# A mixture-of-experts tail rebuilt around one spread of the routing weights, with the engines' orders permuted

### Which function is being tuned?

```python
x = _layernorm(x + mamba2_two_layers(x))     # 2 x 1024 tokens, width 128
x = _layernorm(x + ternary_ffn(x))           # 128 -> 512 -> 128
x = _layernorm(x + rwkv_attention(x))        # 16 heads of 64
x = _layernorm(x + moe(x))                   # the stage that the change rebuilds

def moe(x):                                  # E = 16 experts of I = 64 units, top 4 within 2 of 4 groups
    scores = sigmoid(x @ gate_weight.T)
    chosen = top_4_of_the_2_best_groups(scores + e_bias)
    weight = where(chosen, scores, 0)
    combine = weight / (weight.sum(-1, keepdims=True) + 1e-20)
    g = einsum('th,eih->tei', x, gate_proj)
    u = einsum('th,eih->tei', x, up_proj)
    expert_out = einsum('tei,ehi->teh', silu(g) * u, down_proj)
    return einsum('teh,te->th', expert_out, combine)
```

### What does the change do?

The units are interleaved: row r of a block of 128 belongs to expert r modulo 16, so that all eight blocks need the same spread of the weights. Routing writes the weights of a token 8 times side by side (128 columns), and one transpose for each 128 tokens gives the spread in PSUM. The division by the sum of the weights moves behind the down products, into the sum with the residual. VectorE multiplies gate and up, reading up from its PSUM bank, between the steps of the routing; ScalarE's copies and GpSimd's products go, and so do the selection matrix and the split of the weights. Weighing takes two blocks in one instruction. The calls of all five engines stand in another order for the whole program, and the warm-up matmuls are now single ones of 128 columns, at many more places. What is computed is the same.

```diff
@@ TensorE
-            def stay_warm(n, bank, chunks=0):
+            def stay_warm(bank, chunks=0):
                 at(pe, L_ready, chunks)
-                for _ in range(n):
-                    mm(bank[:, 0:2 * P], ones, cst[:, 0:2, :], start=True, stop=True)
+                mm(bank[:, 0:P], ones, ident, start=True, stop=True)
 
             def route_in():
                 for c in range(NOWN):
                     pe.wait_ge(x3_ready, c + 1)
                     last = turn(p_x3T[:, c * Q:(c + 1) * Q], x3[:, c, :], ident)
                 last.then_inc(x3T_full, 1)
+                for _ in range(3):
+                    stay_warm(flat4(p_diff), G)
                 pe.wait_ge(x3T_ready, 1)
...
-            def comb_turn():
...
-            def comb_spread(j):
...
-                mm(pair_c[j % 4], sel_r[:, j * P:(j + 1) * P], combT[:, :], start=True, stop=True).then_inc(c_full, 1)
+            def spread():
+                pe.wait_ge(w_ready, 1)
+                pe.wait_ge(x3T_ready, 1)
+                for c in range(NOWN):
+                    last = turn(p_c[:, c * Q:(c + 1) * Q], w_[:, c, :, :].rearrange("p i e -> p (i e)"), ident)
+                last.then_inc(c_full, 1)
 
             def experts_out(j):
-                pe.wait_ge(c_read, j + 1)
+                pe.wait_ge(c_read, j // 2 + 1)
...
             warm_up()
             turn_in(0)
+            stay_warm(p_out)
+            stay_warm(p_out)
+            stay_warm(p_out)
+            stay_warm(p_out)
             project_dt(0)
             project_x(0, 0)
+            stay_warm(p_out)
             project_x(0, 2)
...
             route_in()
+            stay_warm(flat4(p_diff), G)
+            stay_warm(flat4(p_diff), G)
             experts_in(0)
...
-            stay_warm(2, flat4(p_diff))
             experts_in(5)
+            stay_warm(flat4(p_diff), G)
             experts_in(6)
+            stay_warm(flat4(p_diff), G)
+            spread()
             experts_in(7)
-            comb_turn()
-            comb_spread(0)
-            comb_spread(1)
-            comb_spread(2)
-            comb_spread(3)
             experts_out(0)
             experts_out(1)
-            comb_spread(4)
-            comb_spread(5)
             experts_out(2)
...
@@ ScalarE
-            for j in range(NPR):
-                act.wait_ge(g_full, j + 1)
-                f(sg[j], pair_a[j % 2], ACT.Silu).then_inc(g_read, 1)
-                act.wait_ge(u_full, j + 1)
-                f(up[j], pair_b[j % 2], ACT.Copy).then_inc(u_read, 1)
-            act.wait_ge(combT_full, 1)
-            act.wait_ge(combT_set, 1)
-            f(combT[0:NE, :], p_combT[0:NE, :], ACT.Copy).then_inc(chi_ready, 1)
+            def gate(j):
+                act.wait_ge(g_full, j + 1)
+                f(sg[j], pair_a[j % 2], ACT.Silu).then_inc(g_read, 1)
@@ GpSimd
-            def gate_up(j):
-                pool.wait_ge(g_read, j + 1)
-                pool.wait_ge(u_read, j + 1)
-                v.tensor_tensor(gu[j], sg[j], up[j], ALU.mult).then_inc(gu_ready, 1)
@@ VectorE
-                v.tensor_tensor(w_[:, :, :], sc[:, :, :], chosen[:, :, :], ALU.mult).then_inc(chain, 1)
...
-                v.tensor_tensor(comb[:, :, 0:NE], w_[:, :, :], rden[:, :].unsqueeze(2).broadcast_to([P, NOWN, NE]), ALU.mult).then_inc(comb_ready, 1)
-            def low_weights():
-                dve.wait_ge(chi_ready, 1)
-                v.tensor_tensor(combT[LO:, :], p_combT[0:NE, :], combT[0:NE, :].bitcast(F32), ALU.subtract).then_inc(combT_ready, 1)
+                wide = lambda x: x[:, :, :].unsqueeze(2).broadcast_to([P, NOWN, P // NE, NE])
+                v.tensor_tensor(w_[:, :, :, :], wide(sc), wide(chosen), ALU.mult).then_inc(w_ready, 1)
+            def route_sum():
+                dve.wait_ge(w_ready, 1)
+                v.tensor_reduce(den_e[:, :], w_[:, :, 0, :], AX.X, ALU.add).then_inc(rden_ready, 1)
...
+                v.reciprocal(rden[:, :], den_e[:, :]).then_inc(rden_ready, 1)
+            def gate_up(j):
+                dve.wait_ge(g_read, j + 1)
+                dve.wait_ge(u_full, j + 1)
+                v.tensor_tensor(gu[:, j, :], sg[j], pair_b[j % 2], ALU.mult).then_inc(u_read, 1)
             def weigh(j):
-                dve.wait_ge(gu_ready, j + 1)
-                dve.wait_ge(c_full, j + 1)
-                v.tensor_tensor(gu[j], gu[j], pair_c[j % 4], ALU.mult).then_inc(c_read, 1)
+                dve.wait_ge(u_read, 2 * j + 2)
+                dve.wait_ge(c_full, 1)
+                v.tensor_tensor(gu[:, 2 * j:2 * j + 2, :], gu[:, 2 * j:2 * j + 2, :], p_c.unsqueeze(1).broadcast_to([P, 2, OWN]), ALU.mult)\
+                    .then_inc(c_read, 1)
+            def last_sum(c):
+                dve.wait_ge(moe_step, NPR)
+                dve.wait_ge(rden_ready, 3)
+                v.scalar_tensor_tensor(s4[:, c, :], p_moe[:, c, :], rden[:, c:c + 1], x3[:, c, :], ALU.mult, ALU.add).then_inc(s4_ready, 1)
...
+            att_moments()
+            x3_norm()
+            route_scores()
+            route_pairs()
+            route_tops()
+            gate_up(0)
+            route_groups()
+            gate_up(1)
+            route_ties()
+            route_count()
+            gate_up(2)
+            route_mask()
+            route_eighth()
+            gate_up(3)
+            route_above()
+            gate_up(4)
+            route_order()
+            route_chosen()
+            route_weights()
+            gate_up(5)
+            gate_up(6)
+            weigh(0)
+            weigh(1)
+            weigh(2)
+            gate_up(7)
+            weigh(3)
+            route_sum()
+            last_sum(0)
+            last_sum(1)
...
@@ the weights, laid out on the host
+    def by_unit(w):
+        return w.transpose(1, 0, 2).reshape(NE * I, D)
...
-        "gproj": f(z["L1_ffn_gate_proj"].reshape(NE * I, D).T), "uproj": f(z["L1_ffn_up_proj"].reshape(NE * I, D).T),
+        "gproj": f(by_unit(z["L1_ffn_gate_proj"]).T), "uproj": f(by_unit(z["L1_ffn_up_proj"]).T),
```

The permuted orders before the experts' stage, cut to one stretch of one engine (GpSimd); the other stretches and engines changed in the same manner:

```diff
             masked(0)
             decayed(0)
+            masked(1)
             decayed(1)
-            masked(1)
             fade(1)
-            decayed(2)
             masked(2)
             fade(2)
+            decayed(2)
+            masked(3)
             decayed(3)
-            masked(3)
```

More of the change, by code:

```diff
@@ L180, in program @@
         x3T = sb("x3T", [P, OWN])
-        ex, sc, sfc, masked, above, equal, count, chosen, w_ = (sb("e_" + n, [P, NOWN, NE]) for n in (
-            "ex sc sfc masked above equal count chosen w").split())
-        comb = sb("e_comb", [P, NOWN, P])
+        ex, sc, sfc, masked, above, equal, count, chosen = (sb("e_" + n, [P, NOWN, NE]) for n in (
+            "ex sc sfc masked above equal count chosen").split())
+        w_ = sb("e_w", [P, NOWN, P // NE, NE])
         mx, mn, t1, t2, t3, gs, gcnt, top8 = (sb("e_" + n, [P, NOWN, k]) for n, k in (
@@ L438, in _ @@
             steps(6)
+            gated_wout(1)
+            masked(4)
             decayed(4)
-            masked(4)
-            gated_wout(1)
+            fade(4)
+            add_input(0)
+            decayed(5)
             steps(7)
-            fade(4)
             fade(5)
-            decayed(5)
             masked(5)
@@ L869, in _ @@
-            project_x(2, 2)
-            chunk_front(7)
             project_x(2, 1)
             project_out(4)
+            project_dt(2)
+            project_x(2, 0)
+            chunk_back(5)
             differences(7)
+            project_x(2, 2)
+            turn_y(5)
             chunk_back(6)
-            turn_y(5)
+            chunk_front(7)
+            sums(2)
+            project_out(5)
             differences(8)
-            project_out(5)
+            chunk_back(7)
+            turn_y(6)
@@ L987, in _ @@
             keys(4, 0)
+            keys(4, 1)
+            keys(5, 0)
+            keys(5, 1)
             own_block(6)
             own_decay(6)
-            keys(4, 1)
             gather(3, 0)
-            keys(5, 0)
+            gather(3, 1)
             own_block(7)
             own_decay(7)
-            keys(5, 1)
-            gather(3, 1)
+            stay_warm(turns[1])
+            stay_warm(turns[1])
             gather(4, 0)
@@ L999, in _ @@
             gather(5, 0)
+            stay_warm(turns[1])
             gather(5, 1)
+            stay_warm(turns[1])
+            stay_warm(turns[1])
+            stay_warm(turns[1])
             att_start()
-            stay_warm(12, turns[1])
-            stay_warm(4, turns[1])
+            stay_warm(turns[1])
+            stay_warm(turns[1])
+            stay_warm(turns[1])
+            stay_warm(turns[1])
+            stay_warm(turns[1])
+            stay_warm(turns[1])
+            stay_warm(turns[1])
+            stay_warm(turns[1])
+            stay_warm(turns[1])
+            stay_warm(turns[1])
+            stay_warm(turns[1])
+            stay_warm(turns[1])
+            stay_warm(turns[1])
+            stay_warm(turns[1])
```

(93 more changed lines are left out.)

480 lines of the change are left out of this document (221 added, 259 removed).

### What did one profiled run look like?

The page is one execution under the profiler, slowest core; times in us unless marked ns, Lnnn a source line. Parts: engine busy times, 40 slices in busy tenths (PEclk is TensorE's granted clock), DMA queues, the critical chain, the costliest instruction groups (busy, mean ns, idle before and its releaser), DMA issues.

```text
span 219.8 us, 3741 instructions; the slowest of 8 cores (215.8 to 219.8 us)
## 1 busy us (share of the span) xinstructions
PE 197.6 (90%) x1094; PEld 155.7 (71%) x1094; DVE 170.9 (78%) x440; ACT 133.8 (61%) x328; POOL 114.2 (52%) x132
## 2 busy tenths in 40 slices
PE   7599999998998999898989869999999979759971
PEld 3347588975787956786979636978787778648871
DVE  6268699887898998879993964676899998947563
ACT  2258987973869739982864456534776516826630
POOL 0432696688393774388995047300488586202520
PEclk9859999999999999999997999979999999985999
DMA  6999920000000000000000000000000000000000
GB/s 107 333 315 246 275 84 1 0 1 3 1 0 3 0 0 1 4 0 0 3 0 0 0 4 0 1 0 3 0 1 0 0 3 1 0 3 0 0 0 24
DMA packets 3802, 7.81 MB, mean 36 GB/s; under 512 B 1523, under 2 KB 1779, under 8 KB 3655
## 3 DMA queue, kind: packets, MB, share of 16 engines
q1 hardware_dynamic: 3783, 7.58, 12.2%
HBM read 7.45 MB, written 0.13 MB: 34 GB/s over the span
## 4 chain that ended last, share of the span: by engine, by line
PE 49%; DVE 20%; ACT 15%; issue 9%; DMA 3%; POOL 2%; SPq 1%; DVEq 0%; ACTq 0%; POOLq 0%
DVE acc L1498 4%; PE turn L555 4%; DMA row<-in_row 3%; PE p_y L608 3%; PE turn L716 2%; ACT L1127 2%; PE turn L790 2%; PE p_out L630 2%; PE turn L729 2%; DVE xn L1468 2%; PE p_ds L814 2%; ACT acc L1089 2%; PE p_ds L765 2%; PE p_diff L578 2%; PE turn L544 2%
## 5 line engine op out<-in xcount | busy, mean ns | idle before, releaser
L1498 DVE SCALAR_TENSOR_TENSOR acc<-pre,par,acc 128x512 f32<-128x512 f32 x36 | 30.4, 876 | 2.9 <-ACT acc L1089 2.7
L320 POOL TENSOR_TENSOR mt<-gm,L 128x512 f32<-128x512 f32 x16 | 22.2, 1386 | 6.8 <-DVE gm L1508 4.0
L312 POOL TENSOR_TENSOR st<-a,cst 128x512 f32<-128x512 f32 x16 | 17.8, 1123 | 14.4 <-PE p_diff L578 8.3
L383 POOL TENSOR_TENSOR w<-w,val 128x512 f32<-128x512 f32 x8 | 12.3, 1548 | 21.4 <-DVE w L1712 21.4
L578 PE MATMUL p_diff<-st,cst 128*128 128x512 f32 x32 | 16.4, 594 | 0.0
L608 PE MATMUL p_y<-xdt,mt 128*128 128x64 f32 x128 | 16.1, 269 | 0.0
L608 PEld LDWEIGHTS p_y<-xdt,mt 128*128 128x128 f32 x128 | 15.6, 192 | 0.0
L1127 ACT ACT_TABLE_LOAD x12 | 15.4, 1283 | 0.2
L329 POOL TENSOR_TENSOR xdec<-xdt,decay 128x256 f32<-128x256 f32 x16 | 12.1, 754 | 5.5 <-DVE btok L1513 4.8
L389 POOL TENSOR_TENSOR w<-run,w 128x512 f32<-128x512 f32 x8 | 11.8, 1482 | 4.9 <-DVE run L1724 4.9
L555 PE MATMUL turn<-u,win 128*128 128x512 f32 x24 | 14.1, 705 | 0.0
(11 more groups left out here) (296 smaller groups left out, 583.3 us busy)
## 6 DMA issues: line engine op xcount, KB each, us to landing
watt<-in_watt SPq DMA_DIRECT2D x1, 1536.0 KB
win<-in_win SPq DMA_DIRECT2D x2, 322.0 KB, 6.7
x<-in_x SPq DMA_DIRECT2D x2, 256.0 KB, 4.9
wvn<-in_wvn SPq DMA_DIRECT2D x1, 512.0 KB
wo<-in_wo SPq DMA_DIRECT2D x1, 512.0 KB
gproj<-in_gproj SPq DMA_DIRECT2D x1, 512.0 KB
uproj<-in_uproj SPq DMA_DIRECT2D x1, 512.0 KB
dproj<-in_dproj SPq DMA_DIRECT2D x1, 512.0 KB
```

What stands on the lines that cost most here:

```text
L312: v.tensor_tensor(st[g % 2][:, :, :], a[n % 2][:, c, :].unsqueeze(2).broadcast_to([P, NH, Q]), tri.unsqueeze(1).broadcast_to([P, NH, Q]), ...
L320: v.tensor_tensor(mt[g % 2][:, :, :], gm[g % 2][:, :].unsqueeze(1).broadcast_to([P, NH, Q]), L[g % 2][:, :, :], ALU.mult).then_inc(mt_read ...
L383: v.tensor_tensor(w[:, :, 0, :], w[:, :, 1, :], val[f_][:, :].unsqueeze(1).broadcast_to([P, 2, OWN]), ALU.mult)\
L1498: v.scalar_tensor_tensor(acc[:, j, :], pre[n % 2][:, j, k:k + TT], par[:, l, w:w + 1], acc[:, j, :], ALU.mult, ALU.add).then_inc(conv_step ...
```

### How long did it take before?

| | |
|---|---|
| time of three runs | 221.92 us median (219.73 to 222.10) |
| profiled execution | 221.6 us |
| span of its slowest core | 219.8 us (cores: 215.8 to 219.8) |
| granted TensorE clock by core | 0.953 to 0.976 |
| busy share of the span | TensorE 90%, VectorE 78%, ScalarE 61%, GpSimd 52% |
| chain that ended last | TensorE 49%, VectorE 20%, ScalarE 15%, issue 9% |

### What was predicted before the run?

The prediction took TensorE to set the experts' time before the change and VectorE after it, with all engines but the DMA queues dense earlier. Sum: 221.9 - 4.2 (experts) - 1.0 (everything before) = 216.7 us, range 213.0 to 219.6.

### Faster or slower?

Change in run time: -4.3%.

The changed kernel takes 212.8 us in place of 221.1 us, each the median of four launches. One launch of the changed kernel, of 231.9 us, ran with a lower clock on one die (0.82 to 0.94); the ratio leaves it out and is 0.957, with a 95% interval of 0.952 to 0.963. By the ratio 9.4 us are gone, by the medians 8.3 us.

What follows compares the result with a forecast made beforehand.

Steps and rivals of the forecast that it cites:

- minus 4.2: Experts' stage: without normalization ahead of the spread, weight split, eight spreads and GpSimd's products, the last down products end at 211.1, not 215.3.
- VectorE's routing gets quicker when GpSimd rests: Experts' routing: three VectorE operations of 0.77 us fall to about 0.2 without GpSimd beside them, some 1.4 us less in all.
- VectorE becomes the limit: Experts' stage: VectorE, given eight gate and up products, replaces TensorE as limit; weighing starts near 206.8 and ends at 210.2.
- 0.9 us of down products: End of the experts' stage: the last down products take 0.9 us after weighing ends at 210.2, giving 211.1.
- the warm-up matmuls around the logits cost about what the better clock returns: Around the logits, ahead of the experts: cost and clock gain of the warm-ups about cancel, so no term in the sum.
- I allow minus 1: Everything before 190 us: small warm-ups may win a little at the 0.71 clock from 10 to 20 us; minus 1 us.
- orders may win or lose: Before 190 us: the permuted instruction order of all engines could go either way; covered by the allowance of minus 1 us.
- the extra warm-up matmuls make TensorE late: Busy TensorE stretches: extra warm-ups and new order delay it 5 us and more, ending at 223; slower by over 1%: 0.05.

### Why was the prediction too cautious?

The main cause of the measured 4.3% is the granted clock of TensorE: small warm-up matmuls stand where the new order leaves TensorE idle. With the old warm-ups put back into the changed kernel, all else left, the ratio to the kernel before was 0.999 (0.995 to 1.003) in place of 0.957. Not all of that is the clock, since the old, wider warm-ups also stand about 2 us in the way at one place. An estimate from cores with and without a low stretch: of 9.7 us that the profile shows, about 6 are the clock (3.1 us in the experts' stage, 1.7 us in the opening, 0.7 and 1.0 us on the way to the attention's first scan, less a little lost in the attention), 2.3 us are the rebuilt experts at the low clock, and the rest is the new order and the smaller size of the warm-ups. The warm-ups are only worth this together with the new order and the rebuilt experts. The same warm-ups in the old kernel made it 2.6% slower.

**Near in size, and partly by luck: "minus 4.2" for the rebuilt experts.** The forecast said that eight spreads, the split of the weights and GpSimd's products leave the path, worth 4.2 us. With the rebuilt experts and their warm-ups alone, and every earlier order as before, the kernel had a ratio of 0.982 (0.975 to 0.988), 4.0 us; by the profile the stage from the first moments of the attention's output to the last sum fell from 21.0 to 15.6 us, 5.4 us. But the forecast counted the clock as nothing, and of these 5.4 us it is 3.1: with the rebuilt experts at the old low clock (their warm-ups taken out of the changed kernel and the two old ones put back) the stage took 18.7 us on the six cores that had the whole low stretch (median of all eight 18.6), 2.3 us less than before.

**Right: VectorE's routing gets quicker when GpSimd rests.** A routing operation on 128x32 elements took 0.77 us while GpSimd multiplied beside it, and 0.19 us in the changed kernel, as forecast. In the old trace such pairs start together, at 200.8 and at 204.21 us, and each GpSimd product takes 0.72 to 0.73 us:

```profile
200.80 0.72 POOL L394 TENSOR_TENSOR run<-er,val 128x256 f32<-128x256 f32 x1 [11.21 <-ACT val L1434]
...
200.81 0.75 DVE L1780 TENSOR_TENSOR e_geq<-e_geq,below 128x32 f32<-128x32 f32 x1
```

The Trainium skill, page "SBUF — State Buffer", section "SBUF: two separate sides", says that the two engines share one port pair, that it is an exclusive lock, which a VectorE operation with two inputs in SBUF needs as well, and that the one that comes second waits for the whole instruction of the other. The trace agrees: 0.75 and 0.77 us beside such a product, 0.19 us without.

**Wrong: "VectorE becomes the limit" of the experts' stage.** It came close, and no more. Weighing began at 200.81 us and TensorE ended its products at 201.57 us; the down products then ran 3.83 us without one wait and ended 1.66 us after the last weighing. The forecast had let only 0.9 us of down products stand behind the last weighing, but had placed the weighing later than it came. It started 7.15 us after the routing's first operation, where the forecast had 8.2. So two errors went against each other. That the stage hangs on TensorE was shown by taking away its warm-ups: the gate and up products slowed down at the low clock, and the stage took 18.6 us in place of 15.6.

**Wrong: "the warm-up matmuls around the logits cost about what the better clock returns".** They return far more. Without them the first gate and up products took 0.85 us each, with them 0.43, and the kernel was 1.6 points, or 3.5 us, slower. What they cost stands in the chain: 0.67 and 0.54 us, the first partly hidden behind a copy of 0.38 us, and twice 0.22 us. The two old wide ones cost 0.86 us. The old trace had both numbers for this term, 0.50 of clock over 4.9 us and 0.85 against 0.45 us for a product. The forecast read the first as a fact of the stage and never asked what TensorE did ahead of it: between 194.37 and 197.30 us it had only two instructions to do, the transposes of x3, 0.67 us together:

```profile
196.17 0.66 PE L779 MATMUL p_out<-cst,x 128*128 128x128 f32 x2 [1.82 <-DVE x L2039]
```

**Wrong in size: "I allow minus 1" for everything before the experts.** It was minus 4.3 us by the profile. The forecast named the stretch from 10 to 20 us at a clock of 0.71 and gave it little. The step that failed is that the low clock was not turned into a term of the sum, stage by stage. The opening gave 1.7 us by the profile, though undoing its warm-ups alone changed the time by only 1.0 us, within the intervals. In the middle the kernel before had lost time twice: the keys product of 512 columns took 2.05 us at the low clock in place of 1.02, and behind it ten warm-up instructions took 2.65 us, in the way of the gather (core 3):

```profile
138.29 1.02 PE L682 MATMUL p_y<-cst,hsq 128*128 128x1 f32 x8 [0.26 <-DVE hsq L1629]
...
140.49 2.05 PE L716 MATMUL turn<-watt,mix_k 128*128 128x512 f32 x2
...
142.75 2.65 PE L774 MATMUL p_diff<-cst 128*128 128x256 f32 x10
```

With the ten small warm-ups of the middle taken out of the changed kernel and the five old wide ones put back, the ratio was 0.978 (0.974 to 0.982), 4.7 us worse; about 2 us of that are the wide ones themselves.

**Right that orders may win or lose; by themselves they won next to nothing.** The Mamba stage took 89.0 us before and 88.9 us after, with dozens of calls permuted. The changed kernel with the old warm-ups had an experts' stage that was 3.7 us shorter, and yet the same time as the kernel before: up to the first moments its cores lost 7.0 us of full clock on average, the kernel before 4.3 us, among others between 121 and 133 us, where the old order had kept the clock. Whether another set of warm-ups would have brought the old order as far was not tried.

**The other side, "the extra warm-up matmuls make TensorE late", was real, but for another kernel.** With the old orders the new warm-ups cost 2.6%: three of them took 1.28 us inside the attention's output product, at a clock of 0.58, and TensorE's wait of 3.00 us for VectorE just ahead of it stayed unfilled. The stretch from the first scan to the first moments took 39.9 us in place of 37.7.

**Why the parts do not simply add.** In the old experts' stage the clock is worth 2.2 us (21.0 us with the low stretch, 18.8 us on cores without one, where TensorE waited for the routing and the split of the weights). The rebuilding at the low clock is worth 2.3 us (18.7). Both together gave 5.4 us (15.6), 0.9 us more than the sum: the rebuilt stage hangs on TensorE nearly from end to end, so only there is its clock worth almost the full amount, 3.1 us for 3.4 us of full clock.

The Trainium skill, page "TensorE: Matmul & The Clock Gate", section "HAM oscillation — how this bites in real kernels", describes a kernel in which waits for a DMA lower TensorE's clock each time, so that the next piece of work starts at the low one. The traces agree in part. With the middle warm-ups taken out, the key products behind waits of 1.36 and 1.42 us took 2.04 us in place of 1.10 on core 0. On core 2 of the same launch they took 1.10 us behind waits of 1.39 and 1.42 us. And near 140 us the clock fell on all cores of the kernel before, with no wait of TensorE longer than 0.26 us from 132 us on (core 3).

### What carries over to other kernels?

For each stretch with a granted clock of 0.50 in the old trace, write a term of its own into the sum: the time that the chain spends in it, at most half of which can come back. How much does depends on which engine ends the stage: 6.8 us at the low clock cost 3.1 us in the rebuilt experts' stage, 2.2 us in the old one and 0.9 us in the attention (38.2 us against 37.3 us on cores of the changed kernel). Warm-up matmuls belong to one order of instructions: if the order changes, they must be placed anew, small ones in the gaps, and none where TensorE is itself on the path. To undo them in an experiment also puts the old ones back, and these have a cost of their own. A rebuilt stage and its clock are to be judged together, since a faster clock is worth little as long as another engine ends the stage.

### What did the runs show of the hardware that was not expected?

Cores of one launch, with the same program, differ in whether the clock falls in a given place. In the kernel before, the stretch from 10 to 20 us had a clock of 1.00 on core 0 and 0.72 on core 7, and this and a second such stretch at 118 us are most of the 3.8 us by which core 7 reached the first moments later. Warm-ups that keep the clock up on more cores thus also help the slowest: with them the cores' spans lie between 206.4 and 210.0 us, all below the shortest before, 215.8 us. Two of the eight cores then had no low stretch before the first moments; in the kernel before all had one.

Sixteen warm-up matmuls did not protect the work behind them: with 16 small ones from 180.23 to 183.97 us, TensorE then waited 0.89 and 3.00 us around four short instructions, and the clock was 0.58 from 189.5 to 193.2 us.

The clock also fell without a long wait. In the kernel before it fell to 0.50 on all eight cores somewhere between 138 and 146 us. On core 3, TensorE's longest wait from 132 to 140 us was 0.26 us, and the last work before the fall held 16 matmuls of a single output column (two groups of eight, 1.02 us each). In the changed kernel seven of the eight cores kept the clock there. Which of the changes did it was not tried.
